# Where 4-bit weights are dequantised, and where the first row's cross attention runs, in a decoder layer

**Trace summary.** One profiled execution on the slowest core, in us unless ns is written; L12 is line 12 of the kernel. 1 busy time (PEld: TensorE's weight loads), 2 busy tenths in 40 slices (PEclk: granted clock), 3 DMA queues, 4 the chain that ended last, 5 costly groups with the idle time before them and its releaser, 6 DMA issues.

```text
span 1485.4 us, 19707 instructions
## 1 busy us (share of the span) xinstructions
PE 1424.7 (96%) x7360; PEld 1169.3 (79%) x7360; DVE 823.4 (55%) x1512; ACT 395.5 (27%) x676; POOL 232.3 (16%) x199
## 2 busy tenths in 40 slices
PE   8999999999999998665999999999999999999998
PEld 6788888888888887453888888888888888888886
DVE  5787878787878787959225234243252342432513
ACT  4322223232323232213222222222222222222221
POOL 3120202020202022336102001001020010010200
PEclk9999999999999999665999999999999999999999
DMA  6000101010111113646001002002010020020000
GB/s 240 29 1 32 54 31 53 31 53 35 50 32 53 36 44 91 180 113 180 29 1 40 28 0 67 0 0 67 0 39 28 0 67 0 0 67 0 28 1 29
DMA packets 40637, 67.95 MB, mean 46 GB/s; under 512 B 9184, under 2 KB 9312, under 8 KB 40448
## 3 DMA queue, kind: packets, MB, share of 16 engines
q1 hardware_dynamic: 40608, 67.56, 14.4%
HBM read 51.82 MB, written 15.73 MB: 45 GB/s over the span
## 4 chain that ended last, share of the span: by engine, by line
PE 53%; DVE 2%; issue 1%; DMA 0%; SPq 0%; ACT 0%; POOL 0%; POOLq 0%; DVEq 0%
PE pup L1025 8%; PE pup L1026 8%; PE pup L1027 8%; PE pdn L1025 8%; PE pdn L1027 8%; PE pdn L1026 8%; PE pxa L1046 2%; PE pxa L1076 1%; PE pxa L1038 1%; DVE w_new L232 1%; PE pxa L1066 0%; PE pxa L1067 0%; DMA mask_s<-in_mask 0%; DVE x_tok L1299 0%; PE pxa L1054 0%
## 5 line engine op out<-in xcount | busy, mean ns | idle before, releaser
L1214 DVE TENSOR_TENSOR hid_l<-hid,hid_h 128x512 fp32r<-128x512 f32 x128 | 94.9, 742 | 446.7 <-ACT hid_h L1174 446.5
L1173 ACT ACTIVATE hid<-pup,bup_s 128x512 f32<-128x512 f32 x128 | 88.1, 688 | 523.8 <-PE pup L1027 523.8
L1025 PE MATMUL pdn<-wd_h,hid_h 128*128 128x512 f32 x512 | 206.2, 403 | 0.0
L1025 PE MATMUL pup<-x_h,w_h 128*128 128x512 f32 x512 | 202.7, 396 | 0.0
L1026 PE MATMUL pup<-x_h,w_l 128*128 128x512 f32 x512 | 202.4, 395 | 0.0
L1026 PE MATMUL pdn<-wd_h,hid_l 128*128 128x512 f32 x512 | 202.3, 395 | 0.0
L1027 PE MATMUL pdn<-wd_l,hid_h 128*128 128x512 f32 x512 | 202.2, 395 | 0.0
L1027 PE MATMUL pup<-x_l,w_h 128*128 128x512 f32 x512 | 202.0, 395 | 0.0
L761 DVE RECIPROCAL sc_T<-sc_T 128x512 f32<-128x512 f32 x32 | 107.1, 3347 | 16.1 <-ACT sc_T L648 16.1
L1025 PEld LDWEIGHTS pup<-x_h,w_h 128*128 128x128 f32 x512 | 96.6, 189 | 22.7
L1027 PEld LDWEIGHTS pdn<-wd_l,hid_h 128*128 128x128 f32 x512 | 96.0, 187 | 23.3
(11 more groups left out here) (197 smaller groups left out, 2500.2 us busy)
## 6 DMA issues: line engine op xcount, KB each, us to landing
x_tok<-in_x SPq DMA_DIRECT2D x8, 1024.0 KB, 5.3
out<-z_out SPq DMA_DIRECT2D x30, 256.0 KB, 2.1
x_raw<-in_xT SPq DMA_DIRECT2D x7, 1024.0 KB, 7.0
x_scratch<-x_tok SPq DMA_DIRECT2D x7, 1024.0 KB, 4.4
x_tok<-x_scratch SPq DMA_DIRECT2D x7, 1024.0 KB, 5.5
x_raw<-in_qup SPq DMA_DIRECT2D x16, 256.0 KB, 4.8
qk_tok<-in_sup SPq DMA_DIRECT2D x32, 128.0 KB, 5.1
x2b<-in_qdn SPq DMA_DIRECT2D x16, 256.0 KB, 4.0
```

The costliest lines, as they stand in the source:

```text
L1025: nc.tensor.matmul(dst, lh, rh, start=first, stop=False)
L1173: nc.scalar.activation(hid[:, f % 2, :], pup[f % 2][:, :], ACT.Relu, bias=bup_s[:, f:f + 1])
L1214: return nc.vector.tensor_tensor(dst, a, hi.bitcast(F32), ALU.subtract)
```

**Old kernel.**

| what | before |
|---|---|
| median of 3 runs | 1487.73 us (1487.46 to 1489.12) |
| the profiled execution | 1487.14 us, span 1485.4 us |
| TensorE busy | 1424.7 us (96%) |
| VectorE busy | 823.4 us (55%) |
| ScalarE busy | 395.5 us (27%) |
| GpSimd busy | 232.3 us (16%) |
| DMA | 67.95 MB, 15.73 MB of it written |

**Reference program.**

```python
x = layernorm(x + retention(x, wqkv, wg, wo, gn_weight, gn_bias))
x = layernorm(x + cross_attention(x, ctx, mask))       # softmax(x ctx^T / sqrt(512)) ctx, masked

# feed-forward, 512 -> 2048 -> 512; scales are per 64 inputs, the factors have rank 16
w_up   = ((w_up_q - 7.5) * repeat(w_up_scale, 64, axis=1)).T
y1     = x @ w_up + b_up + x @ w_up_lora_a @ w_up_lora_b
w_down = ((w_down_q - 7.5) * repeat(w_down_scale, 64, axis=1)).T
x2     = relu(y1)
x      = layernorm(x + x2 @ w_down + b_down + x2 @ w_down_lora_a @ w_down_lora_b)
```

**Patch.** The 32 pieces of both feed-forward weights are dequantised four to a retention row, in the eight parts that project a row (`turn`, class `Stock`). Each piece goes as a high and a low part to a scratch tensor in device memory (`wsc`). The up weights are loaded back when the last projections are done, the down weights at the start of the second block, in four groups. The rank-16 product of a piece takes a place (`L`) in the order of the pass; its input is now one tile with both factors, prepared on the host. The sum moves from VectorE to GpSimd. The layer norm's last step in the retention rows moves from VectorE to ScalarE, and its result is stored, and the next input loaded, in the row that follows.

Row 0 is now handled first, so its retention result is in scratch early, and its cross attention (class `Memory`) runs inside the last retention row (`last_row`). The second block starts with the first `up`. The scores of the cross attention are now computed transposed from high and low parts, and transposed back; before, they were plain f32 products.

```diff
-PASS_BOTH = [("ST", 0), ("ST", 1), ("ST", 2), ("G", 0), ("V", 0), ("ST", 3), ("G", 1), ("V", 1), ("G", 2), ("V", 2),
-             ("G", 3), ("V", 3)]
+PASS_BOTH = [("ST", 0), ("ST", 1), ("ST", 2), ("G", 0), ("V", 0), ("ST", 3), ("G", 1), ("V", 1), ("L", 0), ("G", 2),
+             ("V", 2), ("L", 1), ("G", 3), ("V", 3), ("L", 2), ("L", 3)]
...
+THEN_BOTH = [("G", 0), ("V", 0), ("ST", 3), ("T", 0), ("T", 1), ("G", 1), ("T", 2), ("V", 1), ("L", 0), ("T", 3),
+             ("G", 2), ("T", 4), ("V", 2), ("L", 1), ("T", 5), ("G", 3), ("T", 6), ("V", 3), ("L", 2), ("T", 7)]
...
+    # class Memory, the cross attention of either block
+    def scores(self, pe, r):
+        pe.wait_ge(self.t1_hi, NK * r + 3)
+        pe.wait_ge(self.t1_lo, NK * r + 3)
+        pe.wait_ge(self.ctxt_hi, r + 1)
+        pe.wait_ge(self.ctxt_lo, r + 1)
+        for k in range(NK):
+            if k == NK - 1:
+                pe.wait_ge(self.t1_hi, NK * (r + 1))
+                pe.wait_ge(self.t1_lo, NK * (r + 1))
+            both = self.ctx_hl[:, k, :, :].rearrange("p n m -> p (n m)")
+            self.nc.tensor.matmul(self.pxa[0][:, :], both, self.x1_h[:, k, :], start=(k == 0), stop=False)
+            last = self.nc.tensor.matmul(self.pxa[0][:, :], both, self.x1_l[:, k, :], start=False, stop=(k == NK - 1))
+        last.then_inc(self.sct_done, 1)
+
+    def transpose_scores(self, pe, r):
+        pe.wait_ge(self.sct_read, r + 1)
+        for c in range(NC):
+            last = self.nc.tensor.transpose(self.pxa[1][:, c * P:(c + 1) * P],
+                                            self.sm2[:, c, :, :].rearrange("p n m -> p (n m)"), self.ident)
+        last.then_inc(self.sc_done, 1)
...
+    # class Stock, the pieces of the feed-forward weights
+    def load_q(self, sp, n):
+        wait(sp, self.scaled, n)
+        sp.dma_start(self.q[:, :], self.qs[n]).then_inc(self.q_in, 16)
+
+    def load_s(self, sp, n, slot):
+        wait(sp, self.lo_done, n - 3)
+        for r in range(P // QB):
+            sp.dma_start(self.w[r * QB:(r + 1) * QB, slot, :],
+                         self.ss[n, r:r + 1, :].to_broadcast([QB, 512])).then_inc(self.s_in[slot], 16)
+
+    def load_lora(self, sp, n):
+        wait(sp, self.st_lo, 2 * n)
+        sp.dma_start(self.l_raw[:, :], self.ls[n]).then_inc(self.l_in, 16)
+
+    def store(self, sp, n):
+        sp.wait_ge(self.lo_done, n + 1)
+        sp.dma_start(self.wsc[n].rearrange("a p c -> p a c"), self.hl[:, :, :].bitcast(F32)).then_inc(self.stored, 16)
+
+    def split_lora(self, act, n):
+        act.wait_ge(self.l_in, 16 * (n + 1))
+        self.nc.scalar.activation(self.l_st[:, :], self.l_raw[:, :], ACT.Copy).then_inc(self.st_hi, 1)
+
+    def split_lora_lo(self, pool, n):
+        pool.wait_ge(self.st_hi, n + 1)
+        for half, (at, cols) in enumerate(((L_AT[1], slice(0, P)), (L_AT[2], slice(P, P + 512)))):
+            rows = slice(at, at + R)
+            self.nc.gpsimd.tensor_tensor(self.l_st[rows, cols], self.l_raw[rows, cols],
+                                         self.l_st[rows, cols].bitcast(F32), ALU.subtract).then_inc(self.st_lo, 1)
+            pool.wait_ge(self.st_lo, 2 * n + half + 1)
+
+    def product(self, pe, n, bank):
+        pe.wait_ge(self.st_lo, 2 * (n + 1))
+        self.nc.tensor.matmul(bank[:, :], self.l_st[:, 0:P], self.l_st[:, P:P + 512],
+                              start=True, stop=True).then_inc(self.l_done, 1)
+
+    def read_product(self, act, n, bank, pas_read):
+        act.wait_ge(self.l_done, n + 1)
+        wait(act, self.summed, n)
+        self.nc.scalar.activation(self.l_sum[:, :], bank[:, :], ACT.Copy).then_inc(pas_read, 1)
+
+    def scale(self, dve, b, i):
+        n = self.at(b, i)
+        dve.wait_ge(self.q_in, 16 * (n + 1))
+        dve.wait_ge(self.s_in[i], 16 * 2 * (b + 2))
+        self.nc.vector.scalar_tensor_tensor(self.w[:, i, :], self.q[:, :], -7.5, self.w[:, i, :],
+                                            ALU.add, ALU.mult).then_inc(self.scaled, 1)
+
+    def add(self, pool, n, slot, pas_read, read):
+        pool.wait_ge(self.scaled, n + 1)
+        pool.wait_ge(pas_read, read)
+        w = self.w[:, slot, :]
+        self.nc.gpsimd.tensor_tensor(w, w, self.l_sum[:, :], ALU.add).then_inc(self.summed, 1)
...
+    # the retention block, load queue
+                if proj:
+                    for i in range(NP):
+                        if not more and i == NP - 1:
+                            sp.wait_ge(g_done, NP * B)
+                            sp.wait_ge(v_done, NC * B)
+                            sp.wait_ge(stock.stored, 16 * NF)
+                            for k in range(NK):
+                                for a, w in enumerate((w1_h, w1_l)):
+                                    sp.dma_start(w[:, k, :].rearrange("p (f c) -> p f c", f=4).bitcast(F32),
+                                                 wsc[4 * k:4 * k + 4, a].rearrange("f p c -> p f c")).then_inc(up_in, 16)
+                        turn(i)
+                if proj and not more:
+                    sp.wait_ge(t_done, 2 * NP * B)
+                    sp.wait_ge(s_done, (NC - 1) * B)
+                    memory.load_context(sp, 0, ctxT, ctx_in, mask)
...
+    # the retention block, TensorE
+            def last_row(b):
+                def stats(p):
+                    head_stats(b, p, pass_bank(b, True, False, ("ST", p)))
+
+                pe.wait_ge(s_read, (NC - 1) * B)
+                memory.transpose_x1(pe, 0, 0)
+                memory.transpose_x1(pe, 0, 1)
+                retention(b, 0)
+                memory.transpose_x1(pe, 0, 2)
+                memory.transpose_x1(pe, 0, 3)
+                scores(b, 1)
+                stats(0)
+                retention(b, 1)
+                memory.scores(pe, 0)
+                scores(b, 2)
+                stats(1)
+                retention(b, 2)
+                memory.transpose_scores(pe, 0)
+                scores(b, 3)
+                stats(2)
+                retention(b, 3)
+                memory.transpose_probs(pe, 0)
+                stats(3)
+                for c in range(NC):
+                    memory.read_memory(pe, 0, c)
+                project_out(b, 0)
+                memory.transpose_x2(pe, 0, 0)
+                memory.transpose_x2(pe, 0, 1)
+                project_out(b, 1)
+                memory.transpose_x2(pe, 0, 2)
+                memory.transpose_x2(pe, 0, 3)
+                project_out(b, 2)
+                project_out(b, 3)
...
+    # the retention block, ScalarE: one turn
+                def turn(i, bank):
+                    n = stock.at(b, i)
+                    stock.read_product(act, n, bank, pas_read)
+                    if more or i < NP - 1:
+                        stock.split_lora(act, n + 1)
+                    if not (first and i == 0):
+                        stock.hi(act, n - 1, (i - 1) % NP)
...
+    # the feed-forward block, load queue, before its first row
+                    sp.dma_start(bup_s[:, :], bup).then_inc(z_free[0], 16)
+                    sp.dma_start(bdn_s[:, :], bdn.to_broadcast([P, D])).then_inc(z_free[1], 16)
+                    for f in range(0, NF, 4):
+                        for a, w in enumerate((wd_h, wd_l)):
+                            sp.dma_start(w[:, f:f + 4, :].bitcast(F32),
+                                         wsc[NF + f:NF + f + 4, a].rearrange("f p c -> p f c")).then_inc(wd_in[f // 4], 16)
```

More of the change, by code:

```diff
@@ L92, in tables, with pieces, cols @@
     return np.ascontiguousarray(tab.astype(f)), np.concatenate([causal, heads, np.eye(P, dtype=f)], axis=1)
+def pieces(a):
+    def cols(m):
+        return m.reshape(m.shape[0], -1, 512).transpose(1, 0, 2)
+    tiles, scales, loras = [], [], []
+    for name, (q, s, la, lb) in {"up": ("w_up_q", "w_up_scale", "w_up_lora_a", "w_up_lora_b"),
+                                 "down": ("w_down_q", "w_down_scale", "w_down_lora_a", "w_down_lora_b")}.items():
+        q, s, la, lb = a["L0_ffn_" + q].T, a["L0_ffn_" + s].T, a["L0_ffn_" + la].T, a["L0_ffn_" + lb]
+        for k in range(q.shape[0] // P):
+            tiles.append(cols(q[k * P:(k + 1) * P]))
+            scales.append(cols(s[2 * k:2 * k + 2]))
+            left, right = la[:, k * P:(k + 1) * P], cols(lb)
+            loras += [stacked(np.concatenate([left, r], axis=1), L_AT, LK) for r in right]
+    return {"qs": np.ascontiguousarray(np.concatenate(tiles)), "ss": np.ascontiguousarray(np.concatenate(scales)),
+            "ls": np.ascontiguousarray(np.stack(loras))}
 def stacked(a, rows, total):
@@ L143 @@
-PIECES_BESIDE = {7: 3, 8: 3, 9: 1, 10: 1, 11: 1, 12: 1, 13: 2}
-PIECES_AHEAD = 4
 HEAD = 2
[L148 to L248, removed]
@@ L355, in _, with turn @@
             sp.dma_start(v_tok[:, :, :], wvg[:, :, 0:D]).then_inc(wv_in, 16)
-            def part(b, ret, proj, more):
+            for n in range(NP - 1):
+                stock.load_s(sp, n, n)
+            stock.load_lora(sp, 0)
+            stock.load_q(sp, 0)
```

(284 more changed lines are left out.)

590 lines of the change are left out of this document (335 added, 255 removed).

**Effect.** New time over old: 0.9929, so faster.

| what | before | after |
|---|---|---|
| median | 1488.42 us (1487.46 to 1489.8, 4 runs) | 1478.02 us (1476.26 to 1479.69, 4 runs) |
| the profiled execution | 1487.14 us, span 1485.4 us | 1479.69 us, span 1477.8 us |
| TensorE busy | 1424.7 us | 1408.1 us |
| ScalarE busy | 395.5 us | 474.1 us |
| GpSimd busy | 232.3 us | 325.1 us |

The ratio to the time before is 0.9929, with a 95% interval of 0.9912 to 0.9946: about 10 us faster, where 26 were forecast.

A forecast was written before the change was run, and what follows sets the result against it. TensorE was taken to bound the retention rows, with a hole before the feed-forward rows. Transition -33, factor products +7, turns' waits +8, feed-forward scores -8 gave -26, about 1461 us, range 1438 to 1478.

The forecast's parts named there:

- The transition: Between last retention row and first feed-forward row: first down product at about 672 us instead of 704.64, 33 us earlier.
- 10 us of waiting for the context: Before the first down product: some 10 us, as the context stands in one queue behind 8.4 MB of up weights.
- The named terms: Up to the first down product: row of about 65 us from 580, down weights' first load 8 us, context wait 10.
- the turns' waits: In rows with turns: waits for VectorE, GpSimd and the loads, perhaps 1 us a row, 8 us in all.
- the four products of a row: On TensorE in the rows with turns: 32 factor products at 0.23 us each, 7 us in all.
- The forecast's own way to a slower kernel: Each of 32 turns stalls TensorE by 1.5 us, some 48 us against 34: about 1502 us; slower 0.07.
- The feed-forward rows: Cross attention scores as split products and transposes: 1.2 us saved in each of seven rows, 8 us back.
- the forecast's 32 us for these 8.4 MB: Up weights ahead of the context in one queue: 32 us to load 8.4 MB at 260 GB/s.

**Why the prediction was right in its direction and wrong in its size.**

**The main cause.** The change dequantises four pieces of the weights beside each row that the retention block projects (four turns), and so empties the stretch between the two blocks. It takes 35.8 us out of the way to the first down product of the feed-forward block (190.0 to 154.3 us from the seventh row with retention) and 4.7 us out of the feed-forward rows. It gives 32.9 us back in the retention rows, and 22.8 of those in the first row alone, the one that only projects. Without the four turns of that row, and so with four pieces left out, the kernel took 1459.4 us instead of 1478.0: those turns cost 18.7 us, more than the 10.4 us that the whole change gained.

**The transition: right in its sum, less so in its reasons.** The forecast put the first down product 33 us earlier before the costs of the turns; measured from the seventh row with retention on, it is 35.8 us nearer. It kept the last retention row at its length, since the first row's cross attention replaces the dequantising on VectorE, and added 10 us of waiting for the context. TensorE waited 12.0 us there for the context's parts, and the row, from its mark to its last residual sum, grew by 8.6 us (55.5 to 64.1). But VectorE, the reason given, was far less loaded: busy 38.8 of 64.8 us there, where it had been 50.6 of 56.2. The named terms also add up to a first down product at 663 us (580 + 65 + 8 + 10) and not at 672; the other 9 us have no figure of their own. From the row's last residual sum to the first down product the kernel after took 18.2 us, where the forecast leaves 17, 8 of them worked out. So the agreement is in part luck. This sum is read from the two traces; no run took the move of the cross attention back by itself.

**The step that failed: the turns' waits, put at 1 us a row.** The forecast took one figure for all eight rows with turns, 8 us in total, and with 0.9 us for the four products of a row it had 1.9 us a row. The first row took 22.8 us more, 18.7 of them by its turns. It is not like the others. In the seven later rows a turn runs beside retention work that keeps TensorE busy, 69.86 of 70 us at full clock. In the first row there is nothing but projections, transposes, gates and turns, and ScalarE does their copies in program order. Its copies of the transposes, which TensorE needs for the next transposes and for the first scores, and its copies of the next row's input stand behind the turn's own steps: the copy of the product, the split of the next factors and the high part of the piece before. The Trainium skill's page "TensorE: Matmul & The Clock Gate" (section "Architectural detail: the array is 16× 32×32, not 1× 128×128") states that ScalarE and VectorE take their instructions strictly in order. The trace agrees: ScalarE stood idle for 7.79 us in front of one high part while a finished transpose waited for its copy, and TensorE stood idle for 6.42 us until that copy was made. The forecast's own way to a slower kernel, a stall of 1.5 us in each of the 32 turns, does not fit either: a turn cost 4.7 us in the first row (18.7 / 4) and 0.4 us in six later ones (1.68 / 4).

**What held ScalarE, with the size of each.** The high and low part of a piece have one buffer, and the high part waits until the piece before has been stored. The store stood in the load queue behind a load that waits for VectorE's scaling, and that behind a reciprocal of 3.35 us. With three buffers more for the first row, so that no high part waits for a store, the kernel took 1471.5 us, and the second row began 6.5 us earlier. With the last turn also moved behind the last transposes and the copies of the next input it took 1465.2 us, and the row began another 4.5 us earlier, though not one instruction less was run. What is left of the row's turns is worth 7.5 us more, and 4.3 us of its lengthening are there without any turn; what these are made of was not isolated.

**Repairing only the queue's order gained nothing.** With the store issued ahead of the loads the second row began 3.6 us earlier, but the kernel took 1477.5 us. TensorE's wait for the context in the last retention row grew from 12.0 to 16.4 us, since the up weights, in front of the context in the queue, were no earlier (605.97 us against 606.01): in the turns before them ScalarE now waited up to 2.16 us for a load of factors behind the store. A gain at the start counted only where the loads at the end started earlier with it; with the three buffers they did, at 599.48 us.

**The clock added to it.** From 56 to 84 us TensorE was busy 14.19 of 28 us in the kernel after and its granted clock was 0.77 on average, so part of its work ran at the lower of its two levels, 1.2 GHz: from 82 to 88 us, where it was busy throughout, the granted clock was 0.50, and its products there followed each other every 0.43 us instead of 0.23. By these two spacings the 15 products from 81.99 us on cost some 3 us (an estimate). Without the turns in that row it was busy 26.97 us of the same stretch, at a granted clock of 1.00.

**The other rows: close.** Six later rows cost 1.68 us more each, 10.05 us, where the forecast had 1.9. Its 0.23 us a product gives 0.92 of that. In one such row the projections that follow the factor products start up to 0.4 us later behind the transposes, twice, 0.6 us in all, with TensorE's weight loads waiting for ScalarE to free the bank; products now take places in the same two banks. The rest was not isolated.

**The feed-forward rows: close.** The forecast was 1.2 us a row. The bias addition on GpSimd, once a row, comes every 97.7 us instead of 98.7, so a row gains 1.0 us. In the stretch from the first down product to the end 4.7 us are left of seven rows' 7. Of the missing 2.3 us the first twelve down products take 1.8: most of them followed each other every 0.43 us, at the lower clock, 4.6 us (701.75 to 706.32) instead of 2.8.

**Put together.** Forecast: 33 us out, 15 in, 8 out, which makes 26. Measured in the traces: 35.8 out, 32.9 in, 4.7 out, which makes 7.6 us between the two profiled executions; between the medians it is 10.4 us.

**What to carry to other kernels.**

Work that is spread evenly over the passes of a loop does not cost evenly: price the passes at the ends by themselves, above all a first one that has no other work to cover waits. Follow each new step on an engine that works in order to the copies that stand behind it, and ask which of them another engine is waiting for. Where one buffer links a store, a load queue and an engine's order, as here, a wait in one holds up all three; more buffers (6.5 us here) and a later place in the order (6.3 us more) took no work away and together gained more than the whole change had (10.4 us).

**What the runs showed of the hardware that was not expected.**

- GpSimd's subtraction on 16 partitions of 512 columns took 1.28 us, as long as the one on 128 partitions of 512 columns (1.28 us, in the same timeline): few partitions saved nothing, and the two splits of a turn's factors took 1.8 to 2.4 us of GpSimd in the first row.
- While the up weights came back from scratch, the DMA engines moved 385 GB/s from 610 to 620 us, where the loads before the change had moved 260 GB/s in their best stretch shown; the forecast's 32 us for these 8.4 MB was too long. The wait for the context was none the shorter, 12.0 us where 10 were forecast: the loads began only at 606.01 us, and the context behind them had landed at 634.8 us, when ScalarE's wait for it ended.
